# Decoder layer on one core: x rounded behind the batch's last query slot, and a new order of the first batch

### Which function is being tuned?

```python
x = layernorm(x + window_attention(x))   # 16 query heads, 4 key heads, head size 128, rotary
                                         # embedding, window 128, softmax, output projection
x = layernorm(x + x @ A.T)               # A: 256x256 per batch, softmax of query @ key.T,
                                         # query and key projected from the context alone
x = layernorm(x + experts(x))            # 2 shared and 16 routed experts of 176, top 4 gates
```

### Which lines change?

- `split_x` and `x_low` of batch b + 1 are done in the window of batch b, as "next x": on ACT at 11.6, which is behind slot q7, probs_hi 8 and heads_hi0 1 and ahead of exp 11; on POOL at 11.7, which is behind normalise 11 and ahead of normalise 12. The wait of `split_x` on `projected` is dropped, since ACT's slot q7 has waited for it. Batch 0's own split stands among the work done once, at the place it had.
- The loops of ACT and POOL run two passes instead of three, and the last window is written out behind them, without "next x".
- PE issues one idle product instead of two.
- `energy 3` follows `energy 2` ahead of slot q0 (it stood behind slot q1). `attT 0` stands behind slot q1, and `attT 1` to `attT 3` behind turn 0, turn 1 and turn 2 (before: `attT 0` ahead of slot q3, `attT 1` behind score 2, `attT 2` and `attT 3` behind turn 0 and turn 1). On DVE all four `e_top` and `e_rsum 0` stand ahead of slot q0; on ACT `e_exp 0` ahead of slot q0, `attT 0` ahead of slot q2, and `e_exp 3` ahead of `e_exp 2`. On POOL `e_norm 0` stands ahead of the first rotary sum.
- The low part of piece q1 goes from POOL to DVE, where it stands behind slot k0; on ACT its high part too stands behind slot k0.
- The context's array in memory gets 14 columns of zeros, so that its tokens start at column 272 instead of 258.

The core of the diff:

```diff
-    "act": {"x": -2.5, "slot": 0, "exp": 0.75, ...
+    "act": {"next x": 11.6, "slot": 0, "exp": 0.75, ...
-    "pool": {"x": -2.45, "slot": 0, "normalise": 0.5, ...
+    "pool": {"next x": 11.7, "slot": 0, "normalise": 0.5, ...
-PIECE_AT = dict(zip(PIECE_NAMES, (-2.1, -2.05, -1.6, 2.2, 3.1, 5.4, 6.6, 8.1, 10.1, 12.1)))
-POOL_PIECES = ["q1"]
+PIECE_AT = dict(zip(PIECE_NAMES, (-2.1, -2.05, -0.95, 2.2, 3.1, 5.4, 6.6, 8.1, 10.1, 12.1)))
 ONCE_AT = {
-    "pe": {"cross 0": -2.6, "cross 1": -2.4, "energy 0": -2.3, "energy 1": -2.25, "energy 2": -2.2,
-           "energy 3": -0.7, "attT 0": 1.2, "attT 1": 2.2, "attT 2": 3.3, "attT 3": 4.2},
-    "act": {"cross 0": -2.6, "cross 1": -2.4, "e_exp 0": -0.95, "e_exp 1": -0.7, "e_exp 2": -0.3, "e_exp 3": 0.8,
-            "attT 0": 1.4, "attT 1": 2.4, "attT 2": 3.5, "attT 3": 4.4},
-    "dve": {"cross 0": -2.6, "cross 1": -2.4, "e_top 0": -1.9, "e_top 1": -1.85, "e_top 2": -1.3, "e_top 3": -0.6,
-            "e_rsum 0": -0.65, "e_rsum 1": -0.45, "e_rsum 2": 0.3, "e_rsum 3": 1.3},
-    "pool": {"e_norm 0": -0.4, "e_norm 1": 0.9, "e_norm 2": 1.9, "e_norm 3": 2.9},
+    "pe": {"cross 0": -2.6, "cross 1": -2.4, "energy 0": -2.3, "energy 1": -2.25, "energy 2": -2.2, "energy 3": -2.15,
+           "attT 0": -0.7, "attT 1": 3.2, "attT 2": 4.2, "attT 3": 5.2},
+    "act": {"cross 0": -2.6, "x": -2.5, "cross 1": -2.4, "e_exp 0": -1.3, "e_exp 1": -0.7, "attT 0": -0.65,
+            "e_exp 3": -0.3, "e_exp 2": 0.85, "attT 1": 3.4, "attT 2": 4.4, "attT 3": 5.4},
+    "dve": {"cross 0": -2.6, "cross 1": -2.4, "e_top 0": -1.9, "e_top 1": -1.85, "e_top 2": -1.8, "e_top 3": -1.75,
+            "e_rsum 0": -1.3, "e_rsum 1": -0.45, "e_rsum 3": 0.3, "e_rsum 2": 1.3},
+    "pool": {"x": -2.45, "e_norm 0": -1.3, "e_norm 1": -0.4, "e_norm 2": 1.9, "e_norm 3": 2.9},
 }
...
-            keep_busy(2)
+            keep_busy(1)
...
-            def split_x(b, _):
+            def split_x(b):
                 e.wait_ge(ld_xt, 16 * (b + 1))
-                if not (isinstance(b, int) and b == 0):
-                    e.wait_ge(projected, NSLOT * b - len(LATE))
                 nc.scalar.copy(xT_hi[:], xraw[:]).then_inc(x_hi_done, 1)
...
             take_turn("act", 0, (0, "once"), doers)
-            with e.Fori(1, B) as b:
+            with e.Fori(1, B - 1) as b:
                 take_turn("act", b, (0, 1), doers)
+            take_turn("act", B - 1, (0, 1), dict(doers, **{"next x": lambda b, _: None}))
...
             take_turn("pool", 0, (0, "once"), doers)
-            with e.Fori(1, B) as b:
+            with e.Fori(1, B - 1) as b:
                 take_turn("pool", b, (0, 1), doers)
+            take_turn("pool", B - 1, (0, 1), dict(doers, **{"next x": lambda b, _: None}))
```

More of the change, by code:

```diff
@@ L44 @@
 CX = 128
+CROSS = 2 * D + 16
 NS, NR, KR, FF = 2, 16, 4, 176
@@ L106 @@
            "out1": 11},
-    "act": {"x": -2.5, "slot": 0, "exp": 0.75, "probs_hi": 3, "heads_hi0": 7.25, "heads_hi1": 9.25,
+    "act": {"next x": 11.6, "slot": 0, "exp": 0.75, "probs_hi": 3, "heads_hi0": 7.25, "heads_hi1": 9.25,
             "normed 1": 25.2, "normed 2": 28.95},
@@ L110 @@
             "residual": 22.75, "moments 1": 23, "moments 2": 26.75},
-    "pool": {"x": -2.45, "slot": 0, "normalise": 0.5, "norm 1": 22.75, "norm 2": 26.75, "keep": 28.75},
+    "pool": {"next x": 11.7, "slot": 0, "normalise": 0.5, "norm 1": 22.75, "norm 2": 26.75, "keep": 28.75},
 }
@@ L138, in window_order @@
             events += [(SLOT_AT[s] + lag + LATER.get(engine, {}).get(s, 0), work, s) for s in SLOTS if engine != "pool" or s in ROPES]
-        elif work in ("residual", "keep", "x") or " " in work:
+        elif work in ("residual", "keep") or " " in work:
             events.append((lag, work, 0))
@@ L147, in window_order @@
     turns += [(at, "once", name, 0) for name, at in ONCE_AT[engine].items()]
-    turns += [(PIECE_AT[name], "once", "piece", PIECE_NAMES.index(name)) for name in PIECES_OF[engine]]
+    if engine in ("act", "dve"):
+        turns += [(PIECE_AT[name], "once", "piece", PIECE_NAMES.index(name)) for name in PIECE_NAMES]
     return [(window, work, of) for _, window, work, of in sorted(turns, key=lambda e: e[0])]
@@ L485, in piece_low @@
         def piece_low(e, name):
[L487 to L490, removed]
+            e.wait_ge(w_lo, PIECE_NAMES.index(name) + 1)
         def stage_view(n):
@@ L1000, in slot @@
                 if kind == "y":
[L1001 to L1002 removed]
+                    e.wait_ge(w_lo, len(PIECES))
                     e.sem_inc(act_passed, 1)
@@ L1057, in once @@
             def once(work, of):
-                if work == "piece":
+                if work == "x":
+                    split_x(0)
+                elif work == "piece":
                     piece(of)
@@ L1080, in _ @@
                 e.sem_inc(s, 1)
-            doers = {"x": split_x, "slot": slot, "exp": softmax_exp, "probs_hi": probs_hi, "once": once,
+            doers = {"next x": lambda b, _: split_x(b + 1), "slot": slot, "exp": softmax_exp, "probs_hi": probs_hi, "once": once,
                      "heads_hi0": lambda b, g: heads_hi(b, g, 0), "heads_hi1": lambda b, g: heads_hi(b, g, 1),
@@ L1557, in layer_norm, with x_low @@
                 assert done[0] == NEWTON_STEPS
-            def x_low(b, _):
+            def x_low(b):
                 e.wait_ge(x_hi_done, b + 1)
@@ L1563, in once @@
             def once(work, of):
-                if work == "piece":
-                    e.wait_ge(w_hi, of + 1)
-                    nc.gpsimd.tensor_tensor(PIECES[of][2], stage_view(of), PIECES[of][1].bitcast(F32),
-                                            ALU.subtract).then_inc(w_lo_pool, 1)
+                if work == "x":
+                    x_low(0)
                     return
@@ L1577, in _ @@
                 e.sem_inc(s, AHEAD)
-            doers = {"x": x_low, "once": once, "slot": slot, "normalise": normalise, "keep": keep, "norm 1": lambda b, _: layer_norm(b, 0),
+            doers = {"next x": lambda b, _: x_low(b + 1), "once": once, "slot": slot, "normalise": normalise, "keep": keep, "norm 1": lambda b, _: layer_norm(b, 0),
                      "norm 2": lambda b, _: layer_norm(b, 1)}
             take_turn("pool", 0, (0, "once"), doers)
-            with e.Fori(1, B) as b:
+            with e.Fori(1, B - 1) as b:
                 take_turn("pool", b, (0, 1), doers)
+            take_turn("pool", B - 1, (0, 1), dict(doers, **{"next x": lambda b, _: None}))
             z = B - 1
@@ L1610 @@
     "pe": once_order("pe", {f"cross {h}": [f"xp {a} {h}" for a in range(2)] for h in range(2)}),
-    "act": once_order("act", {f"cross {h}": [f"xqT {h}"] for h in range(2)}),
+    "act": once_order("act", {"x": [], **{f"cross {h}": [f"xqT {h}"] for h in range(2)}}),
     "dve": once_order("dve", {f"cross {h}": [f"xkT {h}"] for h in range(2)}),
```

12 lines of the change are left out of this document (5 added, 7 removed).

### What did one profiled run look like?

How to read it: one execution, slowest core, us unless ns; L and a number is a source line. 1 busy time by engine, 2 the same in 40 slices (tenths; PEclk the granted TensorE clock), 3 DMA queues, 4 the chain that set the end, 5 groups by cost and what they waited for, 6 DMA issues and landing times.

```text
span 423.9 us, 8304 instructions
## 1 busy us (share of the span) xinstructions
PE 393.0 (93%) x2528; PEld 353.1 (83%) x2528; DVE 276.8 (65%) x777; ACT 265.7 (63%) x661; POOL 189.4 (45%) x327
## 2 busy tenths in 40 slices
PE   8965997999995999995999998999999999999995
PEld 3864895999984998985998987888988998998995
DVE  1946797487874587883686795776567645744445
ACT  3866896477766586764676768466685744443443
POOL 1448376346466355465445565578776500000000
PEclk9986899799999899999999999999999999999998
DMA  7603230000000000000000039532232231342221
GB/s 250 228 2 101 71 103 2 25 3 0 2 2 2 25 0 0 0 0 0 0 0 0 0 90 350 180 96 89 75 98 88 87 80 49 101 141 90 94 70 49
DMA packets 18723, 27.99 MB, mean 66 GB/s; under 512 B 2166, under 2 KB 9832, under 8 KB 18696
## 3 DMA queue, kind: packets, MB, share of 16 engines
q1 hardware_dynamic: 18696, 27.65, 20.4%
HBM read 26.53 MB, written 1.11 MB: 65 GB/s over the span
## 4 chain that ended last, share of the span: by engine, by line
PE 81%; ACT 6%; DVE 4%; issue 4%; POOL 4%; DVEq 0%; ACTq 0%; POOLq 0%
PE bank L645 22%; PE bank L646 21%; PE bank L647 21%; PE bank L771 5%; PE bank L782 4%; PE bank L770 3%; PE bank L743 2%; ACT probs L1022 1%; PE bank L838 1%; POOL nprobs L1512 1%; ACT probs L1020 1%; PE bank L737 1%; PE bank L641 1%; POOL xT_lo L1561 1%; PE bank L846 1%
## 5 line engine op out<-in xcount | busy, mean ns | idle before, releaser
L947 ACT ACTIVATE hid<-bank,small_sb 128x512 f32<-128x512 f32 x48 | 33.0, 687 | 56.1 <-PE bank L647 47.5
L1168 DVE TENSOR_TENSOR hid<-hid,gate_rows 128x512 f32<-128x512 f32 (+1 forms) x44 | 31.9, 724 | 48.2 <-ACT hid L947 48.0
L1511 POOL TENSOR_SCALAR nprobs<-probs,rsums 128x128 f32<-128x128 f32 x64 | 24.8, 387 | 85.4 <-DVE rsums L1287 69.2
L646 PE MATMUL bank<-w_lo,hid_hi 128*128 128x256 f32 (+1 forms) x200 | 56.4, 282 | 0.0
L1013 ACT COPY swapped<-bank 64x512 f32<-64x512 f32 x40 | 23.3, 583 | 47.2 <-PE bank L647 46.8
L645 PE MATMUL bank<-xT_hi,wq_hi 128*128 128x256 f32 x128 | 40.9, 319 | 12.9 <-POOL xT_lo L1561 12.3
L1503 POOL TENSOR_TENSOR queryT<-by_cos,by_sin 128x512 f32<-128x512 f32 x32 | 41.1, 1286 | 10.3 <-DVE by_sin L1271 9.4
L1280 DVE CUSTOM_DVE_ANT_0 scores<-bank,tables 128x128 f32<-128x128 f32 x64 | 18.1, 283 | 36.4 <-PE bank L771 34.5
L771 PE MATMUL bank<-keyT,queryT 128*128 128x256 f32 x128 | 40.1, 396 | 0.0
L1151 DVE TENSOR_TENSOR hid_lo<-hid,hid_hi 128x512 fp32r<-128x512 f32 x48 | 36.1, 753 | 5.4 <-ACT hid_hi L968 5.4
L647 PE MATMUL bank<-x2T_hi,w_lo 128*128 128x512 f32 (+1 forms) x100 | 39.6, 396 | 0.0
(11 more groups left out here) (161 smaller groups left out, 1262.0 us busy)
## 6 DMA issues: line engine op xcount, KB each, us to landing
w_raw<-in_w SPq DMA_DIRECT2D x4, 1024.0 KB, 12.3
gate_rows<-gates_d SPq DMA_DIRECT2D x16, 256.0 KB, 3.2
stage<-in_wq SPq DMA_DIRECT2D x4, 512.0 KB, 7.7
stage<-in_wo SPq DMA_DIRECT2D x4, 512.0 KB, 3.9
gate_rows<-gates_d SPq DMA_DIRECT2D x8, 224.0 KB, 3.2
w_raw<-in_w SPq DMA_DIRECT2D x2, 768.0 KB, 7.8
gate_rows<-gates_d SPq DMA_DIRECT2D x8, 192.0 KB, 2.8
gate_rows<-gates_d SPq DMA_DIRECT2D x8, 160.0 KB, 2.5
```

The lines of the kernel that those rows point to most:

```text
L646: nc.tensor.matmul(o, sh, ml, start=False, stop=False, **kw)
L947: nc.scalar.activation(hid[:, u % 2, :], z_bank[u % 3][:], ACT.Relu, bias=b1_cols[:, i % NC:i % NC + 1]).then_inc(relu_done, 1)
L1168: nc.vector.tensor_tensor(own, own, gate_rows[rows, i % 3, :], ALU.mult).then_inc(gated, 1)
L1511: nc.gpsimd.tensor_scalar(nprobs[:, u, 0:W], probs[:, u, 0:W], rsums[:, u, 0:1], 1.0, ALU.mult, ALU.mult)
```

### What were the times without the change?

| what | value |
|---|---|
| median of 3 runs | 424.59 us (422.93 to 426.31) |
| the profiled execution | 425.93 us, of which 423.9 us are the span from first to last instruction |
| PE busy, share of the span | 393.0 us, 93% |
| DVE, ACT, POOL busy | 65%, 63%, 45% |
| mean granted PE clock | 0.965 of full speed |

### What was expected?

PE bounds the kernel, idling longest at slot q0 for x's low part (12.3 us). From the profiled 425.9 us, -11.7 - 5.6 + 0.2 + 0 - 3.2 = -20.3 gives 405.6; median put at 405 us, range 399 to 414.

### Faster or slower?

Run time went down by 5.2%.

The changed kernel takes 402.47 us (median of 10 runs, 401.61 to 403.08) against 424.25 us of the kernel before beside it (10 runs, 422.24 to 427.52). The ratio is 0.9479 [0.9449, 0.9509], 21.8 us less. Medians are of all runs and ratios of fast runs alone, so that beside e1, e2, e6 and e8, where 5 of 29 runs of the kernel before count as slow, the ratio gives a gain about 1 us smaller than the medians do. The forecast was 405, its range 399 to 414. The profiled execution took 402.72 us with a span of 400.9, where before it was 425.93 and 423.9. Lines of the kernel after are four to six lower than before: `three` is L641 to L643, a turn is L778, `attT` L857, `x_low` L1557.

The account below looks back on a forecast made before the run.

Parts of the forecast that it names:

- The window ends: At slot q0 of three later batches: PE's 12.3 us wait for x's low part nearly goes, -11.7 us, plus the clock's gain.
- the clock: Behind the three window-end waits: 12.5 us at the lower clock return to full speed, -5.6 us, at most 6.2.
- the wait is only renamed: Rival at window ends: softmax chain paces PE, which stops at turn 12 or 13 instead; 431 us; chance 0.03.
- something else holds q0: Rival at window ends: bank freeing or weights hold q0, so most of the wait stays; 420 to 425 us; chance 0.05.
- The low part of x is late again: Rival at window ends: POOL, slowed by neighbours, takes up to 1.0 us more for `x_low`; 409 to 416 us; chance 0.15.
- The start: Up to batch 0's slot q0: one idle product fewer, energy 3 added; +0.2 us, bounds -0.5 and +0.9.
- From q1 to q3: First window: q1 waits some 4 us for its low part, `attT 0` no longer waits; 0, bounds -1.5 and +2.
- From q3 to the first value slot: First window: later transpositions of A let PE go through; value slot at 41.5 to 43.5, gain 3.2 us, bounds 0 and 4.5.
- the sign: First window: the first value slot should come between 41 and 44 us; at 46 or later the forecast is wrong.
- The rest: Written-out last window of ACT and POOL: value 0, bounds 0 and 2.5 us; the context's columns of zeros: 0.
- the first batch gives nothing: Rival in the first window: q1's wait costs 4 us, later waits change places; 408 to 412 us; chance 0.17.

Follow-up runs that it names:

- e1: Kernel before with only "next x" and the last window written out, old first batch kept: 407.68 us, ratio 0.9619.
- e2: Kernel before with the whole change except "next x" and the written-out window: 419.02 us, ratio 0.9894.
- e6: Kernel before with 14 unread products of 512 columns ahead of slot q0 in each loop pass, so PE works while waiting: 420.06 us, ratio 0.9909.
- e8: Kernel before with only the last window of ACT and POOL written out behind a loop of two passes: 425.47 us, ratio 1.0031.
- e7: Changed kernel with `x_low` on POOL behind normalise 12 instead of ahead of it: 405.13 us, ratio 0.9558.
- e3: Changed kernel with two idle products again instead of one: 402.56 us, ratio 0.9477.
- e4: Changed kernel with piece q1 as before: low part back on POOL, high part on ACT behind piece k: 401.8 us, ratio 0.9457.
- e9: Changed kernel with next x earlier: copy on ACT right behind slot q7, `x_low` on POOL ahead of normalise 11: 403.48 us, ratio 0.9495.
- e10: Changed kernel with `attT 2` behind slot q4 and `attT 3` behind the first value slot: 400.45 us, ratio 0.942.
- e12: Changed kernel with the edits of e4, e9 and e10 together: 400.88 us, ratio 0.9428.

### Why was the prediction right, and where it failed?

**The window ends: right in place and size.** Forecast -11.7 for the waits and -5.6 for the clock. The waits went from 12.3 to 0.7, so -11.6, and the leftover is where the prediction saw it: none at the first end, 0.33 us at the second and third (forecast 0.2 and 0.1 for the pushed layer norm). Everything from the first value slot on is 17.8 us shorter, which leaves 6.2 beside the waits; e6 measured the clock at 4.8 of them (4.7 by the starts of q0). So the clock's own price is about 0.8 below the 5.6 taken, and 1.4 us of the gain stay unassigned. The rival that the wait is only renamed is out: e1 shows no new wait at a turn or a score, with ACT and POOL as full as in the kernel after. So is the rival that something else holds q0: at all three ends it follows turn 11 within 0.6 us.

**"The low part of x is late again" happened in its first half.** `x_low` at the first end took 2.26 us instead of 1.26, beside a low part of an output weight on DVE (1.32 us at 62.73). That is the 1.0 us more that the rival named. The Trainium skill ("SBUF — State Buffer", Who interferes with whom) has a DVE instruction with two SBUF inputs and a GpSimd instruction that reads SBUF exclude one another; the trace agrees, as DVE's low part ran on for 1.10 us beside `x_low` (to 64.05) and `x_low` took 1.0 us longer. It cost PE nothing, but only just: `x_low` began at 62.95 and ended 0.05 us ahead of q0. What made up for it is the work ahead of it, normalise 11, whose 1.44 us in the old rows had gone into the prediction and which now took 0.48. e7 shows how thin the margin is: one place back on POOL, and there are 3.7 us of waits.

**The start: right in size, not in what sets it.** +0.1 where +0.2 was taken. The prediction let DVE's low part of piece q0 set the start. In the kernel after that part was done at 12.20 (10.97 + 1.23), half a microsecond ahead of q0 at 12.74, while PE's score matrices of A ran right up to it, and ahead of them PE had waited for the second half of the context:

```profile
7.65 1.99 PE L834 MATMUL bank<-cross_sb 128*128 128x512 f32 x4 [1.07 <-DMA cross_sb<-in_cross]
9.47 3.62 PE L842 MATMUL bank<-xkT,xqT 128*128 128x256 f32 x16
10.97 1.23 DVE L1147 TENSOR_TENSOR wq_lo<-stage,wq_hi 128x1024 fp32r<-128x1024 f32 x1 [0.54 <-ACT wq_hi L925]
```

So the size was partly luck, the more so as q0 starts anywhere from 11.79 to 12.74 in the profiles of the kernels with one idle product. By the Trainium skill's rule on the throttled clock ("TensorE: Matmul & The Clock Gate", Part 1) the start was to come at its upper bound, +0.9; here the granted clock was 1.00 from 2 us on with one idle product as with two, so the bound was not reached. e3 shows why the idle product is nearly free: q0 came at 12.98 with two of them, since PE then no longer waits the 1.07 us for the second half of the context's transfer.

**"From q1 to q3": the step that failed.** The prediction said that "q1 starts near 20 instead of 16.5, and PE idles some 4 us with its clock falling", and took 0 for the part. It was -2.7. The error is in the reading of the kernel: slot q1 doesn't use piece q1. A slot makes two heads, a piece of the query weights holds four, and the slot of head pair j waits for the piece numbered by half of it:

```python
piece_low(e, "k" if kind == "k" else f"q{j // 2}")
```

So slot q1 takes piece q0, which was ready long before, and piece q1 is first needed by slot q2. The long row on DVE was real, the subtraction ended at 20.85 (19.64 + 1.21, against the forecast's "near 20"), and q2 began at 20.95 behind a wait of 1.56. But by then PE had done slot q1 and `attT 0`, so that the idle time was 1.30 (for the freeing of q1's bank by `by_cos`) and 1.56 instead of 4 in one piece, and the clock stayed at 1.00 until 32 us. PE's waits from q0 to q3 were 0.63 and 3.45 us before and are 1.30 and 1.56 now, 1.2 less. Energy 3, which stood between q1 and q2 (0.7 us from its start to q2's), is now done ahead of q0, and `attT 0` takes 0.60 us at the full clock where it took 1.09 at the lower level. Together that is 2.4 of the 2.7 us. e4 confirms the reading from the other side, as it moves q2 (19.24) and not q1 (17.34 against 17.25).

**"From q3 to the first value slot": right in kind, short in size.** -2.7 for a forecast of -3.2. Turn 1 and `attT 2` waited 2.15 and 2.02 us, as described, and began at 32.41 and 35.04 where about 35 and 37 were written, since q3 came earlier. The profile names no releaser for turn 1, but POOL's normalise 1 ended at 32.31, right ahead of it, as the prediction had it (the line stands in the last section). "The value slot comes at 41.5 to 43.5" therefore missed: it came at 40.33, outside the 41 to 44 given as the sign. Had q3 come at 26.5, the 16.75 us from q3 to the value slot would have put it at 43.3.

**The rest.** Value 0 for the written-out window stands within e8's interval and agrees with its profile. What the sum missed is nearly the one step: -20.3 forecast, -23.0 in the spans, and -2.7 of this from q1 to q3. The rival "the first batch gives nothing" rested on the same misreading and is refuted by e2 (5.9 us, ratio at most 0.9932).

### What carries over to other kernels?

Where a work list is folded into windows, look for the short piece of preparation that stands behind a long dependence in some engine's queue; here one subtraction of 1.26 us held PE for 3 to 4.6 us in each window, and moving it ahead of that dependence gave back the idle time and, on top, some 4 us for every 10 of it from the clock behind the waits (4.8 for 12.3, by e6). Before a wait is costed, read in the code which slot consumes which piece: the number of a buffer need not be that of its reader. Once a wait is down to a few tenths, an earlier place can turn it into a wait for the neighbour in the same queue (e9), so the places on both sides are worth one run each.

### What did the runs show of the hardware?

**The length of a wait did not tell whether the clock falls.** In the kernel after it fell behind two waits of 2.15 and 2.02 us with some 0.6 us of work between them, to 0.59 and 0.56 of full speed as the means of the two stretches from 32 to 40 us, that is for the most part to the lower level, 1.2 GHz. In e10 one wait of 2.17 us at the same turn, with a slot's products behind it, left it at 1.00, and so did e7's wait of 1.90 at slot q0; but in e12 the same 2.17 us with the same slot behind it lowered it. The 3.01 us of the earlier trace rows had made it fall, and in e2 the same 3.01 us at the same place left it at 1.00. I had expected a fall at q1 from one gap, and did not expect one from two shorter ones. So the clock's cost behind a wait of this size differed between executions whose work around the wait stands in the same order.

**Overlapping instructions of POOL and DVE ran longer, and did so more often than I had counted.** In the kernel after, POOL's scaling of 256 columns took 1.52 us at 30.79 against 0.48 at other times, and DVE's subtraction began at 30.80:

```profile
30.79 1.52 POOL L1508 TENSOR_SCALAR nprobs<-probs,rsums 128x256 f32<-128x256 f32 x1
```

This is normalise 1, for which turn 1 stood, so that 1.0 of the 2.15 us ahead of turn 1 is this lengthening. It goes the other way too: DVE's rotary product at 18.31 took 1.41 us instead of 0.68, and POOL's rotary sum had begun ahead of it, at 17.88, and ran to 19.17.

**The spread of the runs shrank with the change**, from 5.3 us (422.24 to 427.52) to 1.5 (401.61 to 403.08). In the profiles of four kernels with the old first batch the first value slot came at 45.56, 45.49, 44.26 and 44.03, so part of the spread may lie there. More of it seems to lie at the window ends: e1, with the old first batch and the new ends, spread by 0.9 us over 4 runs, and e2, with the new first batch and the old ends, by 3.3 over 10. It goes with the clock: of the 29 runs of the kernel before beside them, the shortest (420.45 us) had a mean granted clock of 0.981 and the longest (427.9) 0.962. No run was made to test this.
